# Query outputs in pairs, with the fifth product of each on half of the array's rows

## The chip, the cores and the metric

The kernel runs on one core of a Trainium2 chip. The metric is device time in microseconds. Before the change three runs gave 898.07, 899.84 and 903.22 us; the median is 899.84.

## What is computed

The reference adds to `x` (16 batches of 100 tokens, 512 wide) a cross attention over a context of 361 rows per batch, and then a gated feed-forward layer. Queries and keys go through low-rank matrices:

```
kv_c = kv @ W_kvc            # 128 wide
q_c  = q @ W_dq              # 192 wide
scores = q_nope . k_nope + rope(q_rope) . rope(k_rope), 16 heads
out  = softmax(masked scores) @ v @ W_o
```

Each token attends to nine context rows at most, those up to its own index. The part that matters here is what the kernel makes of `q_c`: for each head a latent query of 128 elements (`q_c` times the head's merged `W_uq` and `W_uk`), and for each two heads a rope query of 2 x 64 elements (`q_c` times `W_qr`).

## The kernel before, in words

A set-up stage (`build_setup`, the first 113 us or so) makes the tables of keys and the merged weights. The attention (`build_attention`) then takes the 1600 tokens in five blocks of 320, and the feed-forward layer (`build_ffn`) does the same again. `blocks_of` (L588) writes block 0 and block 4 out and runs blocks 1 to 3 in a loop. The order of TensorE's work is written out by hand in `body` (L917), and semaphores tie it to ScalarE, VectorE and GpSimd (POOL).

To be exact in reduced matmuls, each operand is split into a high and a low part. `q_c` has 192 rows: 128 of them, and a remainder of 64. In the four tiles of `four` (`qc_hi`, `qc_lo`, `q2_hi`, `q2_lo`, L661) the first two hold the 128 rows, and the last two the remainder, twice, in rows 0 to 63 and again in rows 64 to 127. The weights fit that: `wl_hi` and `wl_lo` have the high and low part for 128 rows, and `wl_2` has, in one tile of 128 rows, the high part of the remainder's weights in rows 0 to 63 and the low part in rows 64 to 127. `wr_hi`, `wr_lo` and `wr_2` are the same for the rope queries. The profile leaves numbers at the end of names out, so `wl_2` and `wr_2` stand there as `wl` and `wr`, and all four query tiles as `four`.

`wl_2` and `wr_2` are written in the set-up: ScalarE writes the high part into all 128 rows (`high_weights`, L340), and VectorE then subtracts on 64 of the rows (`low_weights`, L414, at L430 to L432 and L439 to L440).

A block's query stage makes 24 outputs of 128 x 320: 16 latent ones and 8 rope ones (`q_out`, L721). `query` (L850) makes one output with five products into one PSUM bank: high weights times high query, high times low, low times high, and then `wl_2` times `q2_hi` and `wl_2` times `q2_lo`. The last one gives the high weights times the low query remainder and, from its other 64 rows, low times low. Outputs 0 to 19 go round through four banks (`q_bank`, L731), so output o waits for the copy of output o - 4; outputs 20 to 23 have banks of their own. Even outputs are copied to `q_lat` or `q_rope` by ScalarE (L1021), odd ones by VectorE (L1120). Between its copies VectorE adds back the previous block's result (`add_back`, after outputs 5, 7, 13 and 17, L1121) and takes statistics for the next norm (after 3, 9, 15 and 21). SP stores each sum and loads the next residual (`Residual`, L601).

Around the query stage TensorE has: the turns of the last block's output (`turn_back`, L738, after four outputs), the key turns for step 0 ahead of output 22, those for step 1 after output 23, then the scores of step 0 (L883 to L891). The last stage of a block, L967, multiplies the attended values with the output weights; it waits for `o_lo` of VectorE (L1102), which waits for `o_hi` of ScalarE (L1012).

Of the kernel before, what the change touches and what calls it, by code (L numbers as in the profile page):

```python
# [30 lines left out]
P = 128  # L31
NB, LQ, LK, D = 16, 100, 361, 512
H, HD, R = 16, 128, 64
# [16 lines left out]
TB = STEP * STEPS  # L50
# [114 lines left out]
def build_setup(nc, a, w, ps, ident, table, rows, rowsT, four, ln, qc_mm):  # L165
# [5 lines left out]
    with ExitStack() as ctx:  # L171
# [67 lines left out]
        with nc.Block() as block:  # L239
# [129 lines left out]
            @block.vector  # L369
            def _(dve):  # L370
                done = [0]

                def link(ins):
                    done[0] += 1
                    ins.then_inc(chain, 1)
                    dve.wait_ge(chain, done[0])

                def key_mask_work():

                    neg = w["neg_all"][:, :].rearrange("p (g j) -> p g j", j=WIN)  # L380
                    link(dve.tensor_copy(seghf[:, :], segh[:, :]))
                    link(dve.tensor_tensor(keyh[:, :, :], seghf[:, :].unsqueeze(2).to_broadcast([SR, ALLG, WIN]),
                                           joff9[:, :].unsqueeze(1).to_broadcast([SR, ALLG, WIN]), ALU.add))
                    link(dve.tensor_scalar(neg, keyh[:, :, :], 0.0, float(LK - 1), ALU.max, ALU.min))
                    link(dve.tensor_tensor(neg, neg, keyh[:, :, :], ALU.not_equal))
                    link(dve.tensor_scalar(neg, neg, NEG, None, ALU.mult))

                def index_work():

                    dve.wait_ge(seg_in, 80)  # L390
                    link(dve.tensor_copy(segf[:, :], segp[:, :]))
                    link(dve.tensor_scalar(key[:, :], segf[:, :], joff[:, 0:1], 0.0, ALU.add, ALU.max))
                    link(dve.tensor_scalar(key[:, :], key[:, :], float(LK - 1), None, ALU.min))
                    link(dve.tensor_scalar(empty[:, :], segf[:, :], 0.0, None, ALU.is_lt))
                    link(dve.tensor_scalar(over[:, :], segf[:, :], float(LK - 1 + LOOKBACK), None, ALU.is_gt))
                    link(dve.tensor_tensor(empty[:, :], empty[:, :], over[:, :], ALU.add))

                    link(dve.tensor_scalar(over[:, :], key[:, :], -1.0, float(LK), ALU.mult, ALU.add))
                    link(dve.tensor_tensor(over[:, :], over[:, :], empty[:, :], ALU.mult))
                    link(dve.tensor_tensor(key[:, :], key[:, :], over[:, :], ALU.add))  # L400
                    link(dve.tensor_tensor(key[:, :], key[:, :], base[:, :], ALU.add))
                    link(dve.tensor_copy(w["idx_all"][:, :], key[:, :]))
                    dve.wait_ge(mask_in, 32)
                    link(dve.tensor_copy(w["other"][:, :], other32[:, :]))
                    link(dve.tensor_copy(w["blocks"][:, :].rearrange("p (g k) -> p g k", g=GROUPS),
                                         blocks32[:, :].unsqueeze(1).to_broadcast([P, GROUPS, GR])))

                    dve.memset(done_mark[:, :], 0.0).then_inc(index_ok, 1)

                dve.wait_ge(wkv_hi, 1)  # L410
                dve.tensor_tensor(wkv[:, :, ROW:2 * ROW], wkv_raw[:, :, :], wkv[:, :, 0:ROW].bitcast(F32),
                                  ALU.subtract).then_inc(wkv_lo, 1)

                def low_weights(n, q, i):  # L414

                    dve.wait_ge(part_ev, n + 1)
                    if not isinstance(n, int) or n >= 2:
                        dve.wait_ge(tab_out[i % 2], 16 * (2 * q + i // 2))
                    b = 3 * (i % 2)
                    dve.tensor_tensor(tab[i % 2][:, :, :], ps[:, b:b + 3, 0:ROW], part[i % 2][:, :, :],  # L420
                                      ALU.add).then_inc(tab_sum, 1)

                    def at(name, rows=slice(0, P)):
                        return w[name][rows, bass.ds(n, 1), :].rearrange("p o c -> p (o c)")

                    dve.wait_ge(l_hi, 2 * n + 2)
                    dve.tensor_tensor(at("wl_lo"), ps[:, 6, 0:P], at("wl_hi").bitcast(F32),
                                      ALU.subtract).then_inc(l_lo, 1)

                    low = slice(R, P)  # L430
                    dve.tensor_tensor(at("wl_2", low), ps[low, 6, P:2 * P], at("wl_2", low).bitcast(F32),
                                      ALU.subtract).then_inc(l_lo, 1)  # L432
                    dve.wait_ge(v_hi, n + 1)
                    dve.tensor_tensor(at("wvo_lo"), ps[:, 7, :], at("wvo_hi").bitcast(F32),
                                      ALU.subtract).then_inc(v_lo, 1)
                    dve.wait_ge(r_hi, 2 * n + 2)
                    dve.tensor_tensor(at("wr_lo"), hw[i % 2][:, QR:QR + R], at("wr_hi").bitcast(F32),
                                      ALU.subtract).then_inc(r_lo, 1)
                    dve.tensor_tensor(at("wr_2", low), hw[i % 2][low, QR + R:QR + 2 * R],  # L439
                                      at("wr_2", low).bitcast(F32), ALU.subtract).then_inc(r_lo, 1)  # L440

                def turn(n, q, i):
                    dve.wait_ge(ctx_hi, n + 1)
                    dve.tensor_tensor(lo[i][:, :, 0:LK + 1], raw[i][:, :, 0:LK + 1], hi[i % 2][:, :, 0:LK + 1].bitcast(F32),
                                      ALU.subtract).then_inc(ctx_lo, 1)
                    if not isinstance(n, int) or n >= 1:
                        low_weights(n - 1, q, i - 1)
                    if isinstance(n, int) and n == 0:
                        index_work()
                    if isinstance(n, int):  # L450
                        for piece in ((0, 1, 2, 3), (4,), (5,), (6,))[n]:
                            ln.piece(dve, 0, piece, x_in)

                turns(dve, turn)
                low_weights(NB - 1, 0, NB - 1)
                key_mask_work()

# [186 lines left out]
            sp.wait_ge(s, 32 * BLOCKS)  # L644


def build_attention(nc, block, ctx, a, w, ffn, ps, ident, table, x1, rows, rowsT, four, ln, ln_f, sums, qc_mm):


# [7 lines left out]
    def sem(name):  # L657
        return ctx.enter_context(nc.semaphore(name))

    E = 2 * GROUPS  # L660
    qc_hi, qc_lo, q2_hi, q2_lo = (four[:, i, :] for i in range(4))  # L661
# [16 lines left out]
    with ExitStack() as s2:  # L678
# [18 lines left out]
    res = Residual("res", sem, sums, a["x"], x1)  # L697
# [3 lines left out]
    qc_hi_ok, qc_lo_ok, q_mm, q_act, q_dve = (  # L701
        sem(s) for s in ("qc_hi_ok", "qc_lo_ok", "q_mm", "q_act", "q_dve"))
# [9 lines left out]
    c1, c2, c4, c8, c16, c12, c24 = (Count(n) for n in (1, 2, NLT, STEPS, 16, 12, 24))  # L712
# [8 lines left out]
    q_out = [("lat", h) for h in range(H)] + [("rope", h) for h in range(HH)]  # L721
# [9 lines left out]
    def q_bank(o):  # L731
        return o % 4 if o < 20 else o - 16
# [114 lines left out]
    def _(pe):  # L847
        pe.wait_ge(zeros, 4)

        def query(b, o):  # L850
            kind, h = q_out[o]
            if 4 <= o < 20:
                pe.wait_ge(q_dve if o % 2 else q_act, c12(b, (o - 4) // 2 + 1))
            if kind == "lat":
                v, hs = "wl", slice(h, h + 1)
            else:
                v, hs = "wr", slice(2 * h, 2 * h + 2)
            parts = ((f"{v}_hi", qc_hi), (f"{v}_hi", qc_lo), (f"{v}_lo", qc_hi),
                     (f"{v}_2", q2_hi), (f"{v}_2", q2_lo))
            for n, (wt, xs) in enumerate(parts):  # L860
                last = pe.matmul(ps[:, q_bank(o), 0:TB], w[wt][:, hs, :].rearrange("p h c -> p (h c)"), xs[:, :],  # L861
                                 start=(n == 0), stop=(n == len(parts) - 1))
            last.then_inc(q_mm, 1)

        def turn_keys(b, s):
            pe.wait_ge(rot_ok, c8(b, s + 1))
# [49 lines left out]

        def body(b, first, last_block):  # L917
            pe.wait_ge(qc_lo_ok, c2(b, 2))
            for o in range(4):
                query(b, o)  # L920
            if not first:
                turn_back(pe, b - 1)
            for o in range(4, len(q_out)):
                if o >= 20 and not first:
                    pe.wait_ge(res.summed, c4(b - 1, o - 19))
                if o == 22:
                    pe.wait_ge(q_act, c12(b, 10))
                    pe.wait_ge(q_dve, c12(b, 10))
                    turn_keys(b, 0)
                query(b, o)  # L930
# [30 lines left out]
            for h in range(H):  # L961
                pe.wait_ge(ol_ok, c16(b, h + 1))
                for m in range(KC):
                    cols = slice(m * P, (m + 1) * P)
                    parts = (("wvo_hi", o_hi), ("wvo_hi", o_lo), ("wvo_lo", o_hi))
# [533 lines left out]
```

## Time and profile before

| | |
|---|---|
| runs, us | 898.07, 899.84, 903.22 |
| profiled execution, us | 895.66 |
| its span, us | 894.0 |
| TensorE busy | 820.6 us, 92% |
| VectorE, ScalarE, GpSimd busy | 54%, 47%, 32% |
| mean granted clock of TensorE | 0.978 |

In the rows PE is TensorE's matmul, PEld its weight load, DVE is VectorE, ACT is ScalarE. "128*64" is the shape of the weights in the array (rows by columns), "128x320" partitions by elements. Matmuls are pipelined, so their records are longer than the distance from one to the next; what a stream costs is read from the distance of the starts.

### The profile page before, as it was taken

The page shows a single profiled execution, that of the slowest core. Times are in us where ns is not written, and L with a number is a line of the kernel's source. Part 1 is how long each engine was busy: PE and PEld are TensorE (multiplying, and loading weights), DVE is VectorE, ACT ScalarE, POOL GpSimd, SP SyncE. Part 2 cuts the span into 40 slices and gives each one's busy share as a digit, 9 for nine tenths or more (in the row PEclk, how much of TensorE's full clock was granted, in tenths as well). Part 3 has the DMA queues.
Part 4 walks back from the last instruction along what each step waited for, and adds up shares of the span by engine and source line. Part 5 has one row for each costly group of instructions (what it writes and reads, how often), then busy time and mean ns, then how long its engine had stood idle before and what let it go on. Part 6 is the DMA issues. An engine that isn't in the chain of part 4 may idle for free.

```text
span 894.0 us, 15764 instructions
## 1 busy us (share of the span) xinstructions
PE 820.6 (92%) x5662; PEld 778.6 (87%) x5662; DVE 480.5 (54%) x986; ACT 422.4 (47%) x979; POOL 282.3 (32%) x433
## 2 busy tenths in 40 slices
PE   3889989997999979998699999997999999999997
PEld 3778778986989769897698988997999999999997
DVE  2977846632657226673266633666458435445342
ACT  3778534643456424464244653456458723223231
POOL 1555578454043540535404355252100000000000
PEclk9999999998999979999799999999999999999999
DMA  9899531021100211002111021201901111212021
GB/s 248 270 309 291 184 84 47 21 74 35 53 21 15 77 30 45 23 16 77 31 37 30 18 71 38 60 22 41 383 15 45 29 55 33 64 29 59 0 75 30
DMA packets 33201, 68.93 MB, mean 77 GB/s; under 512 B 6182, under 2 KB 15414, under 8 KB 33156
## 3 DMA queue, kind: packets, MB, share of 16 engines
q1 hardware_dynamic: 24100, 41.81, 16.1%
q0 software_dynamic: 9056, 26.52, 9.1%
q8 instruction: 29, 0.48, 0.2%
q14 instruction: 16, 0.13, 0.1%
HBM read 57.03 MB, written 11.27 MB: 76 GB/s over the span
## 4 chain that ended last, share of the span: by engine, by line
PE 72%; ACT 5%; DVE 5%; issue 3%; another core or an unknown queue 1%; POOL 0%; DVEq 0%; ACTq 0%; POOLq 0%
PE ps L1246 16%; PE ps L967 15%; PE ps L861 9%; PE ps L1278 8%; PE ps L913 5%; PE ps L891 5%; PE ps L888 5%; PE ps L903 2%; DVE o_lo L1102 2%; ACT o_hi L1012 2%; PE ps L883 2%; ACT q_lat L1004 1%; PE ps L744 1%; PE ps L158 1%
## 5 line engine op out<-in xcount | busy, mean ns | idle before, releaser
L1102 DVE TENSOR_TENSOR o_lo<-q_lat,o_hi 128x320 fp32r<-128x320 f32 x80 | 62.1, 781 | 142.6 <-ACT o_hi L1012 125.0
L796 POOL DMA_INDIRECT gathered<-kv_table,idx x120 | 127.6, 1064 | 34.9 <-issue 33.5
L967 PE MATMUL ps<-o_hi,wvo_hi 128*128 128x320 f32 x320 | 109.0, 341 | 28.9 <-DVE o_lo L1102 22.0
L1012 ACT ACTIVATE o_hi<-q_lat 128x320 fp32r<-128x320 f32 x80 | 64.6, 814 | 109.4 <-PE ps L967 92.4
L967 PE MATMUL ps<-o_hi,wvo_lo 128*128 128x320 f32 x320 | 103.2, 322 | 0.0
L967 PE MATMUL ps<-o_lo,wvo_hi 128*128 128x320 f32 x320 | 103.1, 322 | 0.0
L967 PEld LDWEIGHTS ps<-o_hi,wvo_hi 128*128 128x128 f32 x320 | 63.8, 199 | 42.7 <-DVE o_lo L1102 33.8
L891 PE MATMUL ps<-key_ropeT,q_rope 128*112 128x126 f32 x480 | 90.7, 270 | 0.0
L888 PE MATMUL ps<-key_latT,q_lat 128*112 128x126 f32 x480 | 90.7, 270 | 0.0
L810 POOL TENSOR_TENSOR rot_c<-gathered,cosq 126x192 f32<-126x192 f32 x40 | 24.5, 612 | 175.4 <-PE ps L873 153.2
L1330 ACT ACTIVATE silu<-ps,ffn_scale 128x320 f32<-128x320 f32 x55 | 29.0, 528 | 97.4 <-PE ps L1246 97.4
L888 PEld LDWEIGHTS ps<-key_latT,q_lat 128*112 128x112 f32 x480 | 72.3, 176 | 0.0
L891 PEld LDWEIGHTS ps<-key_ropeT,q_rope 128*112 128x112 f32 x480 | 68.1, 176 | 0.0
L546 POOL TENSOR_TENSOR lnf_rstd<-lnf_var,lnf_power 80x4 f32<-80x4 f32 x5 | 5.1, 1020 | 197.1 <-DVE lnf_var L540 197.1
L967 PEld LDWEIGHTS ps<-o_lo,wvo_hi 128*128 128x128 f32 x320 | 64.0, 200 | 0.0
L967 PEld LDWEIGHTS ps<-o_hi,wvo_lo 128*128 128x128 f32 x320 | 63.9, 200 | 0.0
L476 PE MATMUL ps<-wkv,ctx_hi 128*128 128x384 f32 x192 | 53.8, 391 | 9.8 <-ACT ctx_hi L338 9.8
L1381 DVE SCALAR_TENSOR_TENSOR hidden<-ps,ffn_scale,silu 128x320 f32<-128x320 f32 x55 | 30.2, 549 | 60.5 <-ACT silu L1330 52.8
L913 PE MATMUL ps<-probT,gathered 126*128 126x224 f32 x240 | 53.4, 358 | 8.4 <-ACT probT L995 8.4
L1246 PE MATMUL ps<-rowsT,hi_front 128*128 128x320 f32 x280 | 53.5, 308 | 0.0
L1004 ACT ACTIVATE q_lat<-ps 128x224 f32<-128x224 f32 x120 | 42.9, 358 | 21.8 <-PE ps L913 18.8
L1246 PE MATMUL ps<-four,hi_front 128*128 128x320 f32 x280 | 53.1, 311 | 0.0
(175 smaller groups left out, 2024.7 us busy)
## 6 DMA issues: line engine op xcount, KB each, us to landing
ctx_raw<-ctxT_dram SPq DMA_DIRECT2D x16, 722.0 KB, 8.0
head_w<-head_w_dram SPq DMA_DIRECT2D x16, 576.0 KB, 5.1
ffn_raw<-ffn_w_dram POOLq DMA_DIRECT2D x11, 768.0 KB, 11.4
kv_table<-tab POOLq DMA_DIRECT2D x16, 288.0 KB, 6.4
rows<-x_dram SPq DMA_DIRECT2D x5, 640.0 KB, 12.4
residual<-x_dram SPq DMA_DIRECT2D x20, 160.0 KB
x_rows<-residual SPq DMA_DIRECT2D x20, 160.0 KB, 2.0
rows<-x_rows SPq DMA_DIRECT2D x5, 640.0 KB, 4.8
```

Of the source, the lines that this page charges most:

```text
L476: return pe.matmul(ps[:, b + t, 0:2 * ROW], hi[i % 2][:, c, t * P:(t + 1) * P], wkv[:, c, :], start=(c == 0), stop=(c == KC - 1), skip_gro ...
L796: pool.indirect_dma_start(out=kvg[:, s % SLOTS, g, :], out_offset=None, in_=table, in_offset=bass.IndirectOffsetOnAxis(ap=idx[:, k:k + 1], ...
L861: last = pe.matmul(ps[:, q_bank(o), 0:TB], w[wt][:, hs, :].rearrange("p h c -> p (h c)"), xs[:, :], start=(n == 0), stop=(n == len(parts) ...
L888: pe.matmul(out, q_lat[:, e, q0:q0 + GQ, :].rearrange("p q i -> p (q i)"), ktn[s % 2][:, g * GR:(g + 1) * GR], start=False, stop=False, sk ...
L891: last = pe.matmul(out, q_rope[:, q0:q0 + GQ, :].rearrange("p q i -> p (q i)"), ktr[s % 2][:, e, g * GR:(g + 1) * GR], start=False, stop=True,
L913: last = pe.matmul(ps[:, 6 + g // 2, at:at + 2 * SR], kvg[:, s % SLOTS, g, 0:KVC], pt[s % 2][:, g * 2 * SR:(g + 1) * 2 * SR], start=True, ...
L967: last = pe.matmul(ps[:, 4 + m, 0:TB], w[wt][:, h, cols], xs[h % 2][:, :], start=(h == 0 and n == 0), stop=(h == H - 1 and n == 2))
L1004: act.activation(q_lat[:, :, q0:q0 + GQ, :].rearrange("p e q i -> p e (q i)"), ps[:, 6 + g // 2, at:at + 2 * SR].rearrange("p (e r) -> p e ...
L1012: act.activation(o_hi[h % 2][:, :], q_lat[:, h % 2, :, h // 2], ACT.Copy).then_inc(oh_ok, 1)
L1102: dve.tensor_tensor(o_lo[h % 2][:, :], q_lat[:, h % 2, :, h // 2], o_hi[h % 2][:, :].bitcast(F32), ALU.subtract).then_inc(ol_ok, 1)
L1246: return pe.matmul(ps[:, 2 * which + c % 2, 0:TB], wt(part, c, which, k), xs[:, k, :], skip_group_check=True, **flags)
L1278: return pe.matmul(ps[:, 4 + m % 2, 0:TB], wt(part, c, 2, m), xs[:, c, :], skip_group_check=True, **flags)
```

## The change

Outputs are made two at a time. For each of the two, four products run as before (`q_full`), then the two fifth products follow one after the other. A fifth product now has 64 rows only: those that hold the high weights, times the same rows of `q2_lo`. So that the two of a pair lie in opposite halves, odd outputs hold the high part in rows 64 to 127 and the low part in rows 0 to 63; the set-up writes them so. The product of the low weights with the low query remainder is no longer formed.

```diff
-                    low = slice(R, P)
+                    low = low_rows(i)
                     dve.tensor_tensor(at("wl_2", low), ps[low, 6, P:2 * P], at("wl_2", low).bitcast(F32),
...
+                    low = low_rows(i // 2)
                     dve.tensor_tensor(at("wr_2", low), hw[i % 2][low, QR + R:QR + 2 * R],
...
+def high_rows(k):
+
+    return slice(0, R) if k % 2 == 0 else slice(R, P)
+
+
+def low_rows(k):
+    return high_rows(k + 1)
...
         def query(b, o):
+            for k in (o, o + 1):
+                if 4 <= k < 20:
+                    pe.wait_ge(q_dve if k % 2 else q_act, c12(b, (k - 4) // 2 + 1))
+                q_full(k)
+            for k in (o, o + 1):
+                wt, hs = q_weights(k)
+                rows_hi = high_rows(k)
+                pe.matmul(ps[:, q_bank(k), 0:TB], w[f"{wt}_2"][rows_hi, hs, :].rearrange("p h c -> p (h c)"),
+                          q2_lo[rows_hi, :], start=False, stop=True, skip_group_check=True).then_inc(q_mm, 1)
...
+        def q_full(o):
+            wt, hs = q_weights(o)
+            parts = ((f"{wt}_hi", qc_hi), (f"{wt}_hi", qc_lo), (f"{wt}_lo", qc_hi), (f"{wt}_2", q2_hi))
+            for n, (name, xs) in enumerate(parts):
+                pe.matmul(ps[:, q_bank(o), 0:TB], w[name][:, hs, :].rearrange("p h c -> p (h c)"), xs[:, :],
+                          start=(n == 0), stop=False, skip_group_check=True)
...
-            for o in range(4):
+            for o in range(0, 4, 2):
                 query(b, o)
             if not first:
                 turn_back(pe, b - 1)
-            for o in range(4, len(q_out)):
+            for o in range(4, len(q_out), 2):
                 if o >= 20 and not first:
-                    pe.wait_ge(res.summed, c4(b - 1, o - 19))
+                    pe.wait_ge(res.summed, c4(b - 1, o - 18))
```

`q_weights` picks the tile and the heads as `query` did.

## Rows read from the trace of the kernel before

**Rows 1.** The page: span, TensorE's busy time, the chain's share by line.

```profile
span 894.0 us, 15764 instructions
PE 820.6 (92%) x5662; PEld 778.6 (87%) x5662; DVE 480.5 (54%) x986; ACT 422.4 (47%) x979; POOL 282.3 (32%) x433
PE ps L1246 16%; PE ps L967 15%; PE ps L861 9%; PE ps L1278 8%; PE ps L913 5%; PE ps L891 5%; PE ps L888 5%; PE ps L903 2%; DVE o_lo L1102 2%; ACT o_hi L1012 2%; PE ps L883 2%; ACT q_lat L1004 1%; PE ps L744 1%; PE ps L158 1%
```

**Rows 2.** The chain that ended last, block 1's query stage: start, us, what.

```profile
226.83 2.93 PE ps L861 x20
229.76 1.75 PE ps L744 x16
231.50 13.20 PE ps L861 x90
...
246.76 0.77 ACT q_rope L1021
...
247.71 0.34 PE ps L883
```

**Rows 3.** Line L861 alone: duration in ns (min/median/max), first and last start.

```profile
L861 PEld LDWEIGHTS ps<-four,wl x160: 187/187/189, 116.5 to 568.7; 128*128 128x128 f32 x160
L861 PE MATMUL ps<-four,wl x160: 304/308/309, 116.6 to 568.8; 128*128 128x320 f32 x160
```

**Rows 4.** Timeline, block 1's query stage: start, us, engine, line, out<-in, idle before.

```profile
234.47 0.78 DVE L1120 COPY q_lat<-ps 128x320 f32<-128x320 f32 x1 [0.17 <-PE ps L861]
...
234.57 0.31 PE L861 MATMUL ps<-four,wl_lo 128*128 128x320 f32 x1
...
234.72 0.45 PE L861 MATMUL ps<-four,wl 128*128 128x320 f32 x2
...
235.01 0.45 PE L861 MATMUL ps<-four,wl_hi 128*128 128x320 f32 x2
235.08 0.69 DVE L640 TENSOR_TENSOR residual<-ps,residual 80x512 f32<-80x512 f32 x1
...
235.21 0.79 ACT L1021 ACTIVATE q_lat<-ps 128x320 f32<-128x320 f32 x1 [0.66 <-PE ps L861]
235.30 0.31 PE L861 MATMUL ps<-four,wl_lo 128*128 128x320 f32 x1
...
236.95 1.52 SPq L617 DMA_DIRECT2D residual<-x_dram  x2
...
239.48 0.69 DVE L640 TENSOR_TENSOR residual<-ps,residual 80x512 f32<-80x512 f32 x1
```

**Rows 5.** Timeline, block 0's query stage: the products after a stall.

```profile
127.54 0.56 PE L861 MATMUL ps<-four,wl_hi 128*128 128x320 f32 x2 [0.22 <-issue]
127.94 0.31 PE L861 MATMUL ps<-four,wl_lo 128*128 128x320 f32 x1
```

**Rows 6.** Timeline, block 1: key turns of step 0 between outputs 21 and 22.

```profile
244.54 0.49 PE L870 MATMUL ps<-ident,gathered 126*128 126x126 f32 x3
244.74 0.77 DVE L1120 COPY q_rope<-ps 128x320 f32<-128x320 f32 x1 [0.69 <-PE ps L861]
244.87 0.49 PE L873 MATMUL ps<-ident,rot 126*64 126x126 f32 x3
245.11 0.53 PE L861 MATMUL ps<-four,wr_hi 128*128 128x320 f32 x2
...
245.39 0.49 ACT L984 ACTIVATE key_latT<-ps 128x378 f32<-128x378 f32 x1 [0.59 <-PE ps L873]
245.48 0.31 PE L861 MATMUL ps<-four,wr_lo 128*128 128x320 f32 x1
```

**Rows 7.** VectorE's group in the set-up: busy us, mean ns of one.

```profile
L431 DVE TENSOR_TENSOR wl<-ps,wl 64x128 f32 x12 | 3.5, 295 | 0.4
```

**Rows 8.** The L967 stages of blocks 1 and 3: busy us by engine, granted clock.

```profile
298.00:339.40 41.40, 34.00 (x193) 31.86 (x194) 12.20 (x17) 11.82 (x16) 21.51 (x25) 0.88 0.15 43
523.30:555.50 32.20, 30.87 (x193) 28.32 (x194) 12.70 (x18) 12.16 (x16) 23.69 (x25) 1.00 0.19 53
```

More of the change, by code:

```diff
@@ L850, in query, with q_weights @@
         def query(b, o):
-            kind, h = q_out[o]
[L852 to L863, printed above, removed]
+            for k in (o, o + 1):
[7 more added lines that the diff above has]
+                          q2_lo[rows_hi, :], start=False, stop=True, skip_group_check=True).then_inc(q_mm, 1)
+        def q_weights(o):
+            kind, h = q_out[o]
+            return ("wl", slice(h, h + 1)) if kind == "lat" else ("wr", slice(2 * h, 2 * h + 2))
+        def q_full(o):
[4 more added lines that the diff above has]
+                          start=(n == 0), stop=False, skip_group_check=True)
         def turn_keys(b, s):
```

## The prediction

> **What bounds the kernel now.** I read the page first. TensorE is busy 92% of a span of 894.0 us, VectorE 54%, and the chain that ended last lies on TensorE for most of its length, 9% of it in the query products of L861 [rows 1]. So I look at whether a shorter query stage is passed on. The chain of waits through block 1 says yes, with one exception [rows 2]: it runs through 20 and then 90 query products, 110 of the block's 120, in 2.93 + 13.20 us with only the turns of the last output (L744) between, which is 146.6 ns each. Then it leaves TensorE: after the key turns of step 0 it goes over ScalarE's key copies and its copy of output 22 to the first scores at 247.71. The last pair's ten products (outputs 22 and 23) are not on it. Blocks 2 to 4 repeat the pattern.
>
> The list for L861 shows what a product costs: a weight load has a record of 187 ns and a product one of 308 ns, yet products follow each other every 147 ns, so loads lie behind the product before [rows 3]. The timeline of two outputs shows the consumers: `wl_lo` (third product) at 234.57 and again at 235.30, 0.73 us per output, and behind it one 0.79 us copy per output, by ScalarE and VectorE in turn; VectorE also does the residual adds (0.69 us), and yet waits 0.17 us for TensorE before the copy at 234.47, which follows one [rows 4].
>
> **The change part by part.** *Number of products.* None goes: five products and five loads for each of 24 outputs, 120 a block, as before. The fifth contracts 64 rows and streams the same 320 columns, so by itself it is no shorter. Time is saved only if the two fifth products of a pair, on opposite row halves, run at the same time: ten slots of 147 ns then become nine and a stagger.
>
> *The stagger.* No row of before has two matmuls on different row halves, so I bound it. Below: zero, a whole slot of 147 ns saved per pair. Above: the second load is not hidden. A product that had to wait for its weights shows this: at 127.54 the first two products after a stall take 0.40 us to the next group where 235.01 to 235.30 takes 0.29 [rows 4, 5], so an exposed load costs about 0.11 us and the pair keeps 0.04. I take 30 ns: the nearest rows are the query products themselves, whose loads are all hidden, and the shortest lead in the trace from a matmul's start to the next is about that (the third 126*64 turn starts two turns of 0.11 us after 244.87, near 245.09, and the product behind it at 245.11 [rows 6]). That leaves 117 ns saved per pair. The Trainium skill, "TensorE: Matmul & The Clock Gate", Part 3, says that matmuls on different row groups start about 4 ns apart; by it the saving would be about 143 ns a pair, 7.9 us in all, and no row of before shows it.
>
> *The sum.* Of 12 pairs in each of five blocks the last is off the chain (a shorter last pair only waits longer for ScalarE), so 11 x 5 = 55 count: 55 x 0.117 = 6.4 us. Bounds: 55 x 0.147 = 8.1 and 55 x 0.04 = 2.2 us saved; the bound on the other side is a rival below.
>
> *Order inside a pair.* Output o now ends together with o+1, some 0.6 us later than it would have. Copies start about 0.34 us after the last product's start and take 0.8 [rows 4], so both banks are free 1.14 us after it. The pair that uses them again starts one slot and one pair (1.35 us) after it, at 1.50: 0.36 us to spare for ScalarE's bank, and four products more for VectorE's. VectorE's longest turn, a copy and an add, is 234.47 to 235.08 and then 0.69 us, 1.30 us in all [rows 4], under the new period of 1.35 by a little. If that cover goes, VectorE's slack on its bank, near 0.95 us, takes a few such turns. Cost: nothing.
>
> *Waits.* The wait for the residual adds rises from one per output to two per pair at outputs 20 and 22; the adds stand behind the copies of 5, 7, 13 and 17 on VectorE, so the fourth ends a pair before output 22 asks. Behind that wait stand only the key turns and the last pair. The third add needs a load by SP that lands at 236.95 + 1.52 = 238.47; the add starts at 239.48 [rows 4]. The three pairs between lose 0.35 us of the 1.0 us to spare. SP and POOL get no new entries and none is moved. *Tail.* ScalarE's copy of output 20 now starts with output 21's, about where VectorE's stands at 244.74; ScalarE is due for the keys at 245.39 [rows 6]. A copy lets the next start after some 0.6 us, so this costs 0 to 0.1 us a block, 0.5 at the most. I take zero. *Set-up.* The rows of `wl_2` and `wr_2` that hold the low part alternate by head. The subtractions keep their sizes (295 ns for 64x128 elements [rows 7]): nothing. What the change leaves out, the low part of the query remainder times the low weights, saves no instruction.
>
> **The rivals.** *1. The mode change stalls TensorE: slower.* Each pair changes from all rows to 64 and back. If at each change the next weights could not be loaded ahead, each would cost the 0.11 us of a product after a stall [rows 5], 0.22 a pair. With the overlap 0.10 stays, 55 x 0.10 = +5.6 us: 905.4; without it +12 us: 912. It decides from 0.06 us a change. The Trainium skill, "TensorEngine Tiling (Array Packing)", Key Properties, states such a rule: a change of tiling mode drains TensorE. Against it: the key turns pass from 126*128 to 126*64 and on to 128*128. Three turns of 126*128 take 0.33 us (244.54 to 244.87), and from the first 126*64 turn to the third product behind them, at 245.48, there is 0.61 us, which is three turns more (0.33) and two products (0.29) with nothing left over [rows 6]. That narrows columns, not rows, so it is no proof.
>
> *2. The halves overlap, but the second load is exposed:* 2.2 us saved, 897.6. For it: each load in the trace starts with the product before it, so the second could have to wait for the first half's start. *3. No overlap at all:* a half product takes a whole slot, 899.8. The records cannot exclude it, as no two matmuls there are on disjoint rows.
>
> *4. The clock and the stalls of the output stage move.* Block 1's L967 stage has 41.4 us at a mean clock of 0.88, block 3's 32.2 at 1.00 [rows 8]; TensorE there idles on VectorE's `o_lo` before the clock falls to the lower level, 1.2 GHz. One stage more with this is +9.2 us, one less -9.2, on top of the main case: 902.6 or 884.2. The change touches nothing in that stage, but starts it earlier.
>
> **How the numbers follow.** The profiled execution took 895.66 us (894.0 of span and 1.7 around it); the median of the runs is 899.84, so the sum would be 889.3 against the profile and 893.4 against the median, which I forecast. About 0.5% (4.5 us) is what a measurement of this kernel can tell: faster means under 895.3, slower over 904.3. Overlap with hidden loads 0.48 (893.4, its own range 891 to 896); stalls at the mode change 0.20 (905.4; where a change costs less than 0.11 it lies inside 0.5%); exposed load 0.13 (897.6); no overlap 0.13 (899.8); the output stage's clock 0.06, either way. Faster: 0.43 of the main case and 0.02 of the last, 0.45. Same: the rest of the main case 0.05, both middle cases 0.25, a small mode cost 0.08, clock 0.02: 0.40. Slower: 0.15. The range goes from full overlap (891.7) less the 2 us by which runs differ to the mode change with overlap: 889.5 to 906.
>
> **What would show it.** In the timeline of after, two 64*128 products in a pair starting within some 30 ns of each other, the next pair about 147 ns after them, and query stages of two outputs every 1.35 us, 110 products on the chain in 14.8 us instead of 16.1. Starts 110 ns apart would be rival 2, 147 rival 3. A gap above 147 ns before the first half product or after the second one is rival 1. If ScalarE or VectorE become what L861 waits for, or the first scores wait no longer for ScalarE's copy, then my cover or my count of 55 is wrong. Output stages of other lengths at other clocks would mean that rival 4 sets the result.

## The result and the profile after

The changed kernel is slower: 915.65 us against 903.11 us in the same comparison (ten runs each), a ratio of 1.0124 with a 95% interval of 1.008 to 1.0167. The ratio and its interval, here and below, are of the fast runs alone, so one of the ten of the changed kernel, 920.34 us, is not in them. The forecast was 893.4, and 915.65 lies outside its range of 889.5 to 906.

The page of after, with the lines that answer to [rows 1]:

```profile
span 911.7 us, 15758 instructions
PE 833.4 (91%) x5662; PEld 771.7 (85%) x5662; DVE 480.7 (53%) x986; ACT 422.9 (46%) x979; POOL 280.3 (31%) x433
PE ps L984 16%; PE ps L1263 16%; PE ps L879 9%; PE ps L1295 8%; PE ps L930 5%; PE ps L908 5%; PE ps L905 5%; PE ps L868 2%; PE ps L920 2%; PE ps L900 2%; ACT o_hi L1029 1%; DVE o_lo L1119 1%; ACT q_lat L1021 1%; PE ps L754 1%
```

The products are as many as before (5662 on TensorE). What was one line, L861, is now two: L879, the four whole products of each output, and L868, the fifth products on half of the rows. Together they hold 11% of the chain where L861 held 9%.

The chain of waits through block 1's query stage (start, us, what) says where that comes from. L754 are the turns of the last output, L887 and L890 the key turns, L900 the first scores:

```profile
229.71 1.17 PE ps L879 x8
...
236.32 1.37 PE ps L879 x8
237.69 0.34 PE ps L868
238.03 1.37 PE ps L879 x8
239.39 0.34 PE ps L868
...
249.63 0.34 PE ps L868
249.97 0.47 PE ps L887 x3
250.44 0.32 PE ps L890 x3
250.77 1.18 PE ps L879 x8
251.94 0.39 PE ps L868 x2
252.34 0.76 ACT q_rope L1038
253.09 0.11 issue
253.21 0.34 PE ps L900
```

A pair takes 1.37 + 0.34 = 1.71 us, where ten products took 1.466 [rows 2]. That only one L868 stands in most of the pieces is the overlap: the other one runs beside it. The eight whole products take 1.37 and not 8 x 0.147 = 1.17. The timeline of one pair shows both in detail:

```profile
237.38 0.31 PE L879 MATMUL ps<-four,wl 128*128 128x320 f32 x1
237.61 0.18 PEld L868 LDWEIGHTS ps<-four,wl 64*128 64x128 f32 x2 [0.19 <-issue]
237.62 0.41 PE L868 MATMUL ps<-four,wl 64*128 64x320 f32 x2
...
237.96 0.30 PEld L879 LDWEIGHTS ps<-four,wl_hi 128*128 128x128 f32 x2 [0.16 <-issue]
237.96 0.56 PE L879 MATMUL ps<-four,wl_hi 128*128 128x320 f32 x2
```

Three things are to be seen. The two half products do run at once: two of them fill 0.41 us, where two whole ones behind a stall fill 0.56 [rows 5], and by the trace's start times they begin 3 to 4 ns apart. The first one starts 0.24 us after the last whole product instead of 0.147, and its load starts with it instead of 0.147 ahead (in [rows 3] loads hide behind the product before). Going back is the same: the next load starts with its product, at 237.96, and these first two whole products have 0.56 us, as after the stall in [rows 5], not 0.45. So at each passing between the whole array and half of it TensorE holds the next load back and no longer lays it behind the product before. It waits for no engine: "issue", which stands before both loads, is time in which nothing that the profile shows holds it up. That it waits for the running products to end is likely, but not shown: the load starts at 237.61, 0.08 us before the end that the record gives the last whole product (237.38 + 0.31), and these ends are modelled.

The price of one passing, by start times: 0.238 - 0.147 = 0.09 us in which the load is held back, and 0.25 - 0.147 = 0.10 us for the load that is no longer hidden, 0.195 us with rounding. Two passings cost 0.39 us a pair and the overlap gives 0.147 less the 4 ns back: +0.24 us, which is 1.706 against 1.466.

By stages, from the start of the first query product to the start of the first scores: 21.04 us before and 23.66 after in blocks 1 to 4 (21.04 to 21.05, 23.66 to 23.67), so +2.62 a block; block 0, which has other stalls too, went from 21.29 to 24.48. That is 13.7 us, where the medians differ by 12.5. The scores and values behind it kept their 50.34 us in blocks 1 to 3, so the loss is passed on undiminished. The two profiles' spans differ by 17.7 us; of the other 4 us or so the set-up has -2.3, the middle of the blocks -0.5, and the output stages +6.9, which the section on the reasons comes to.

### The profile page after: what moved, and what is told of

Same layout as the page of the kernel before. It is cut to its first block, busy times and chain, and to the rows that moved or that the text cites. A ratio compares the mean times of both kernels' runs of the same rounds, so it can differ in the third digit from the quotient of the medians.

```text
span 911.7 us, 15758 instructions
## 1 busy us (share of the span) xinstructions
PE 833.4 (91%) x5662; PEld 771.7 (85%) x5662; DVE 480.7 (53%) x986; ACT 422.9 (46%) x979; POOL 280.3 (31%) x433
## 4 chain that ended last, share of the span: by engine, by line
PE 75%; ACT 4%; DVE 4%; issue 2%; another core or an unknown queue 2%; POOL 0%; DVEq 0%; ACTq 0%; POOLq 0%
PE ps L984 16%; PE ps L1263 16%; PE ps L879 9%; PE ps L1295 8%; PE ps L930 5%; PE ps L908 5%; PE ps L905 5%; PE ps L868 2%; PE ps L920 2%; PE ps L900 2%; ACT o_hi L1029 1%; DVE o_lo L1119 1%; ACT q_lat L1021 1%; PE ps L754 1%
## 5 line engine op out<-in xcount | busy, mean ns | idle before, releaser
L806 POOL DMA_INDIRECT gathered<-kv_table,idx x120 | 125.7, 1048 | 34.9 <-issue 33.4
L1038 ACT ACTIVATE q_lat<-ps 128x320 f32<-128x320 f32 x40 | 32.3, 812 | 46.6 <-PE ps L868 46.6
```

The costliest lines, as they stand in the source:

```text
L806: pool.indirect_dma_start(out=kvg[:, s % SLOTS, g, :], out_offset=None, in_=table, in_offset=bass.IndirectOffsetOnAxis(ap=idx[:, k:k + 1], ...
L1038: act.activation(q_dst(o), ps[:, q_bank(o), 0:TB], ACT.Copy).then_inc(q_act, 1)
```

## The experiments

Theory A: what costs is the passing between products on all rows and products on 64 rows, twice per pair. The rivals are named with the runs.

**The order in pairs alone.**

```diff
-                rows_hi = high_rows(k)
+                rows_hi = slice(0, P)
```

> The changed kernel, but with the fifth product on all 128 rows (it forms the low-times-low product again). Order in pairs stays, the half-array products go. Before: 1.466 us per pair, 21.04 us from the first query product of block 1 to its first scores; changed kernel: 1.706 and 23.66. Theory A (the change between 128-row and 64-row products costs): 1.47 us per pair, 21.0 us, time as before within 0.5%. Rival B (the order in pairs costs, through later copies and bank waits): the stage stays well above 22 us.

Measured: ratio 0.9994 (0.9956 to 1.0032), stage 21.04 us, 1.466 us per pair. Its chain, one pair:

```profile
236.70 1.17 PE ps L879 x8
237.88 0.29 PE ps L868 x2
```

1.17 and 0.29, with no gap at either edge. Rival B is out: the later copies, the bank waits and the double wait for the residual adds cost nothing.

**Both halves of a pair on the same rows.** The set-up is that of before (`low = slice(R, P)` for all heads), and:

```diff
-                rows_hi = high_rows(k)
+                rows_hi = slice(0, R)
```

> Both fifth products of a pair on rows 0 to 63 (high parts there for all heads, as in the kernel before), so the two cannot overlap; everything else as changed. Theory A: the cost of the change stays and the overlap goes, one slot of 0.14 us more per pair: 1.85 us per pair, 25.2 us per stage, some 7 to 8 us above the changed kernel. If the overlap saves nothing in the changed kernel: 1.71 and 23.7, same time as the changed kernel.

Measured: ratio 1.0228 (1.0127 to 1.0329), stage 25.37 us, 1.853 us per pair. Chain, one pair:

```profile
239.43 1.36 PE ps L879 x8
240.79 0.49 PE ps L868 x2
```

The whole products keep 1.36, and the two half products take 0.49 instead of 0.34. So the overlap is real and worth 1.853 - 1.706 = 0.147 us a pair, one slot, as the change meant it to be. It just buys less than the passings cost. As this run pays the same 0.39 us on rows 0 to 63 alone, the use of the other half, rows 64 to 127, is not what costs.

**Fewer rows, but not half the array.** As the last one, with `slice(0, 96)`.

> Fifth products on rows 0 to 95 (the high part and half of the low part; it leaves out half of the low-times-low product). Fewer than 128 rows, but too many for half the array. Theory A (what costs is the passing between whole and half array): no cost, 1.47 us per pair, 21.0 us, time as before. Rival C (any product with fewer rows than its neighbours breaks the stream, for instance because its weights cannot be loaded ahead): 1.7 to 1.9 us per pair.

Measured: ratio 0.9979 (0.9945 to 1.0014), stage 21.05 us, 1.466 us per pair. Timeline of one pair's end:

```profile
241.78 0.31 PE L879 MATMUL ps<-four,wl 128*128 128x320 f32 x1
241.92 0.45 PE L868 MATMUL ps<-four,wl 96*128 96x320 f32 x2
242.21 0.46 PE L879 MATMUL ps<-four,wl_hi 128*128 128x320 f32 x2
```

Starts at 0.14 to 0.15 us throughout. Rival C is out: a product with fewer rows is not slow beside one with all of them. 96 rows pass, 64 do not.

**No passing at all.** Every product is done on the output's own half, twice:

```diff
+            for n in range(5):
+                for turn in range(2):
+                    for k in (o, o + 1):
+                        last = q_half(k, n, start=(n == 0 and turn == 0), stop=(n == 4 and turn == 1))
...
+            return pe.matmul(ps[:, q_bank(o), 0:TB], w[name][rows, hs, :].rearrange("p h c -> p (h c)"),
+                             xs[rows, :], start=start, stop=stop, skip_group_check=True)
```

> All products of the query stage on 64 rows: an even output uses rows 0 to 63 alone, an odd one rows 64 to 127, and each of the five products is done twice (it leaves out the other half of each contraction and counts its own twice), so a pair has 20 half products, ten slots, and no passing between whole and half array inside a run of pairs. Theory A: 1.47 us per pair, stage 21.0 to 22 us with the few changes left, time within 0.7% of before. Rival D (64-row products are slow in themselves, their loads exposed, at 0.09 us or more a slot): 2.4 us per pair or more, stage over 30 us, total over 945 us.

Measured: 1.467 us per pair, stage 21.84 us in blocks 1 to 4. Chain of block 1, where L876 are the query products, L895 and L898 the key turns:

```profile
237.67 3.13 PE ps L876 x40
240.80 1.88 PE ps L754 x16
242.67 13.40 PE ps L876 x179
256.07 0.47 PE ps L895 x3
256.54 0.32 PE ps L898 x3
256.86 1.71 PE ps L876 x20
```

Nine pairs in 13.40 us, each with twenty half products in ten slots: the overlap holds through the whole stretch and all loads are hidden. What is left of the passings stands at the edges, where turns on all rows come in (1.71 for the last pair). Rival D is out. The ratio, 1.0096 (1.0055 to 1.0138), missed the 0.7% that I expected; in the profile block 0's query stage has 28.30 us instead of 21.29. There the first forty products take 5.65 us, where block 1's take 3.13: the mean clock from 119.8 to 126.0 us is 0.56. Behind them the chain has two waits of 3.71 and 2.23 us for "another core or an unknown queue", ahead of VectorE's third and fourth copies, which I did not follow up.

**Four pairs of the twelve.** Half-array fifth products for outputs 16 to 23 alone:

```diff
-                rows_hi = high_rows(k)
+                rows_hi = high_rows(k) if k >= 16 else slice(0, P)
```

> Half-array fifth products for the last four of the 12 pairs alone (rope outputs, 16 to 23); the other eight pairs have theirs on all 128 rows. Theory A (each passing between whole and half array costs about 0.195 us, two per pair, against 0.147 us saved): those pairs take 1.71 us, the others 1.47; three of the four are on the chain, so the stage is 21.04 + 3 x 0.24 = 21.8 us, and the time is 3.6 us (0.4%) above before, too little to be clear. If the cost came once per stage and not per pair: 23.7 as in the changed kernel.

Measured: stage 21.81 us, ratio 1.0052 (1.0005 to 1.0098). Chain of block 1, where the pairs change over:

```profile
244.71 1.17 PE ps L879 x8
245.89 0.34 PE ps L868 x2
246.23 1.37 PE ps L879 x8
247.60 0.34 PE ps L868 x2
```

The cost goes with the number of pairs: the eight whole products have 1.17 us where they follow whole ones and 1.37 behind a half one.

**One half product in a pair.** Even outputs alone on half of the array:

```diff
-                rows_hi = high_rows(k)
+                rows_hi = high_rows(k) if k % 2 == 0 else slice(0, P)
```

> Only even outputs have their fifth product on half the array (rows 0 to 63); odd ones have it on all 128 rows, so there is nothing for a half product to overlap with, and one half product stands between whole ones in each pair. Theory A: ten slots and two passings, 1.467 + 2 x 0.195 = 1.86 us per pair, stage 25.3 us. Rival E (what costs is that two half products run at once, over the array's inputs or PSUM): 1.47 to 1.6 us per pair, stage 21 to 22.5.

Measured: 1.853 us per pair, stage 25.69 us, ratio 1.0239 (1.0127 to 1.0352). Timeline:

```profile
240.84 0.31 PE L879 MATMUL ps<-four,wl 128*128 128x320 f32 x1
241.07 0.75 PE L868 MATMUL ps<-four,wl 64*128 64x320 f32 x2
241.67 0.45 PE L879 MATMUL ps<-four,wl_hi 128*128 128x320 f32 x2
```

(The group of two has one half and one whole product, whose starts are 0.34 us apart.) Alone among whole products the half one costs the same 0.39 us on top of its slot. (The stage is 0.4 us longer than I expected: the twelfth pair, which the expectation leaves out, pays too. From its start to the first scores there are 2.98 us, and 2.60 in the kernel before.) So it is not two products at once that disturb each other: rival E is out.

**Is the slot saved where nothing passes?** As the run without passings, with the fifth product done once:

```diff
-                for turn in range(2):
+                for turn in range(1 if n == 4 else 2):
```

> As the run with all products on the output's own half, but the fifth product once and not twice: nine slots a pair, all in half-array mode (it leaves out the other half of each contraction and counts most of its own twice). It asks whether the slot is really saved where nothing passes between the modes. Theory A: 1.467 - 0.147 = 1.32 us per pair, stage 21.85 - 11 x 0.147 = 20.2 us, time about 4 us under before (ratio 0.995). If the copies of ScalarE and VectorE are the next bound: 1.35 to 1.4 us per pair, stage 20.5 to 21.

Measured: a median of 1.321 us per pair, and 20.08 us in block 4's stage. Chain of block 4 and of block 2:

```profile
581.45 2.84 PE ps L876 x36
584.29 1.88 PE ps L754 x16
586.17 12.07 PE ps L876 x162
```

```profile
345.09 1.94 issue
347.02 0.98 PE ps L876 x9
348.01 1.83 issue
349.83 3.72 PE ps L876 x20
```

Nine pairs in 12.07 us are 1.34 each: the slot is saved, and the copies of ScalarE and VectorE keep up. The time did not follow: 918.85 us, ratio 1.0185 (1.0085 to 1.0284) and not the 0.995 that I expected. Block 2's stage has 23.72 us and block 3's 24.31. In each TensorE waits twice for nothing that the trace shows: just ahead of the first query product (1.94 and 1.92 us), and after nine of them (1.83 and 2.31). Behind that the clock falls: from 349.8 to 353.5 us its mean is 0.57, and the 20 products there take 3.72 us (block 4's first 36 take 2.84). Between 346 and 351 us the only transfer in the trace is one packet of the instruction queue. In block 1 VectorE waits 1.3 us for a residual's load, and block 0 has 27.23 us. Whether TensorE waits there for its code is argued from that packet, not shown: the run with twenty products a pair had no such waits in these blocks. It stays open.

No version here beats the kernel before. An estimate from these numbers: with passings at 0.39 us a pair of them and 0.143 us saved per overlapped pair, 2.7 pairs would have to share one stay in half-array mode before anything is gained; the banks go round after two pairs, so a longer stay would wait for the copies. I did not run it.

## Why the prediction was wrong

*What bounds the kernel* held: the query stage lies on the chain, and the 2.62 us a block show up in the time. *The count of 55* held nearly. From the first query product to the end of the key turns block 1's chain has 21.06 us (229.71 to 250.77), and in the kernel before 18.54:

```profile
226.83 2.93 PE ps L861 x20
...
245.03 0.34 PE ps L873 x3
245.37 0.02 issue
```

So eleven pairs make 2.52 of the 2.62, 0.23 each. The twelfth is not off the chain any more: both its outputs end at once, so ScalarE's copy of output 22 waits for it. It makes the other 0.10: from the key turns' end to the scores there are 2.44 us (250.77 to 253.21) and before 2.34 (245.37 to 247.71).

*The overlap and its stagger* held, and better than I took them: 3 to 4 ns and not 30. The Trainium skill, "TensorE: Matmul & The Clock Gate", Part 3, gives about 4 ns between such starts, and this trace agrees (3 to 4 ns).

*The order in pairs, the waits, the tail and the set-up* at nothing held together: the run with the order alone has the stage of before to 0.01 us in blocks 1 to 4, and no clear difference in time. It does not try the tighter cover at 1.35 us a pair. The run with nine slots does, at 1.32: in blocks 1 to 4 TensorE waited for a copy only once, for 1.0 us in block 1, behind VectorE's wait for a residual.

*The step that failed is the passing from all rows to 64 and back.* I gave it no cost in the likeliest case, because the turns of 126*64 cost nothing between wider ones [rows 6], and wrote beside it that these narrow columns and not rows. That was the point: columns narrowed to 64 pass for free, 96 rows pass for free, and 64 rows cost 0.195 us each way. Rival 1 had the right mechanism, and its price was half of it. It counted the exposed load, 0.11 us, which the runs show at 0.10, and not the 0.09 us before it in which the load is held back. With 0.195 its sum is 55 x 0.24 = 13.2 us instead of 5.6, and the range, built on 5.6, ended too low. (Its lower end is 889.7 by its own working, not 889.5.) The 912 of rival 1 without overlap comes nearer to 915.65 by its number alone, as the halves do overlap. The chance of 0.20 for rival 1 was too small as well: the only rows against it were of another kind of narrowing. The Trainium skill, "TensorEngine Tiling (Array Packing)", Key Properties, says outright that a change of tiling mode drains TensorE. For rows the trace agrees that the change costs, 0.195 us, though it does not show the drain itself; the turns of 126*64 show no such cost for columns.

*The clock and the output stages* (rival 4) do not decide. Block 3's output stage has 32.20 us before [rows 8] and in the windows of after:

```profile
533.30:570.50 37.20, 31.67 (x192) 29.30 (x193) 12.42 (x18) 12.13 (x16) 21.77 (x25) 0.95 0.16 46
```

That is 5 us of the two profiles' difference. But the run with the order alone has 41.20 us there in its profile and no loss against before by its runs, and the profiled execution of before (895.66 us) lies 7.5 us under the median of 903.11. So part of the 17.7 us between the two profiles is one short stage of that execution; the 12.5 us between the medians are near the 13.7 us of the query stages.

## What to carry to other kernels

Two products on opposite row halves do run at once and save a whole slot, but each stay in half-array mode costs about 0.39 us at its two ends: at 320 columns, by the estimate above, it needs three such pairs in a row before it pays. So put row-packed products together and not one pair per group of whole ones, or give a whole stage over to halves (block 4's took 20.08 us that way instead of 21.04, though that run left out half of each contraction and as a whole was slower). Price a change of mode from a row that changes the same thing; a neighbour that narrows the other side of the array is no evidence.

## What the runs showed of the hardware

- 128 to 64 rows, or back: 0.09 us in which the next load is held back, and 0.10 us for that load, which is not hidden. 128 to 96 rows: nothing (1.466 us a pair, as before).
- A stretch of half products alone runs at full rate: twenty in 1.467 us, with their loads hidden.
- Two products on opposite halves start 3 to 4 ns apart, between whole ones too. On the same rows the second starts 0.25 us after the first, as the second whole product does after a passing (0.25), so that is the first one's exposed load.
